# Picking first edges by products for 20 of 25 source blocks, with all edges of the last five gathered

**Profiler page.** The page is one execution under the profiler, slowest core; times in us unless marked ns, Lnnn a source line. Parts: engine busy times, 40 slices in busy tenths (PEclk is TensorE's granted clock), DMA queues, the critical chain, the costliest instruction groups (busy, mean ns, idle before and its releaser), DMA issues.

```text
span 1760.4 us, 30157 instructions
## 1 busy us (share of the span) xinstructions
PE 1355.5 (77%) x11250; PEld 1021.2 (58%) x11250; DVE 1421.1 (81%) x2879; ACT 507.2 (29%) x1074; POOL 821.5 (47%) x831
## 2 busy tenths in 40 slices
PE   0237777776799659999999994855999999989473
PEld 0137777776699526666666673433666666657341
DVE  7889999995853489888888774868998998877486
ACT  4247676772011311221221221142122222212111
POOL 3700000000240176777777773327577777777330
PEclk9968888888899879999999997976999999999787
DMA  6413333331456246877777663154687777766320
GB/s 129 127 57 131 130 149 147 133 130 75 141 169 218 74 147 207 267 244 256 245 266 248 229 219 111 58 164 149 213 261 237 267 256 259 246 219 228 138 64 27
DMA packets 126252, 309.57 MB, mean 176 GB/s; under 512 B 21744, under 2 KB 73408, under 8 KB 125742
## 3 DMA queue, kind: packets, MB, share of 16 engines
q1 hardware_dynamic: 75216, 145.00, 23.2%
q10 hardware_dynamic: 23470, 105.20, 17.5%
q0 software_dynamic: 27440, 57.77, 11.8%
HBM read 167.18 MB, written 140.75 MB: 175 GB/s over the span
## 4 chain that ended last, share of the span: by engine, by line
PE 38%; DVE 29%; issue 11%; POOL 9%; DMA 8%; ACT 3%; ACTq 1%; DVEq 0%; POOLq 0%
PE ps L1190 19%; POOL scanned L1129 7%; DMA scanned<-table,rest_idx 5%; PE ps L1305 5%; DVE scanned L1769 4%; DVE scanned L1766 3%; DVE scanned L1775 3%; PE ps L1317 3%; DVE scanned L2275 3%; DVE accs L2246 3%; PE ps L1215 2%; DVE accs L2228 2%; PE ps L1405 2%; DMA A<-counts 2%; PE ps L1278 1%
## 5 line engine op out<-in xcount | busy, mean ns | idle before, releaser
L1129 POOL DMA_INDIRECT scanned<-table,rest_idx x688 | 689.6, 1002 | 378.8 <-issue 191.1
L1190 PE MATMUL ps<-big,A 125*128 125x128 bf16 (+1 forms) x7500 | 718.1, 253 | 22.3 <-issue 11.1
L1190 PEld LDWEIGHTS ps<-big,A 125*128 125x128 bf16 x7500 | 610.6, 102 | 122.3 <-issue 15.0
L2275 DVE SCALAR_TENSOR_TENSOR scanned<-scanned,rest_neg 128x256 f32<-128x256 f32 x688 | 331.8, 482 | 45.2 <-ACT scanned L947 17.9
L1305 PE MATMUL ps<-S,big 126*128 126x500 bf16 (+1 forms) x1050 | 242.6, 368 | 40.9 <-DVE accs L2246 16.8
L947 ACT ACTIVATE scanned<-scanned 128x512 f32<-128x512 f32 x172 | 107.9, 628 | 492.8 <-DMA scanned<-table,rest_idx 492.4
L2246 DVE TENSOR_TENSOR accs<-accs,ps 128x1000 f32<-128x1000 f32 (+1 forms) x154 | 166.7, 1082 | 79.2 <-PE ps L1317 78.7
L1215 PE MATMUL ps<-scanned 128*128 128x150 bf16 x1050 | 118.3, 257 | 74.4 <-DVE scanned L1775 73.7
L1305 PEld LDWEIGHTS ps<-S,big 126*128 126x128 bf16 x1050 | 98.8, 100 | 130.3 <-DVE accs L2246 24.3
L1148 POOL IOTA Y<- 128x784 int32 x1 | 0.8, 787 | 364.9 <-DVEq L2033 364.9
L2228 DVE TENSOR_TENSOR accs<-accs,ps 128x1000 f32<-128x1000 f32 (+1 forms) x154 | 165.8, 1077 | 1.8 <-DVE sums_t L1883 1.3
(11 more groups left out here) (395 smaller groups left out, 1347.7 us busy)
## 6 DMA issues: line engine op xcount, KB each, us to landing
rest_history<-scanned SPq DMA_DIRECT2D x172, 512.0 KB, 3.8
A<-counts ACTq DMA_DIRECT2D x75, 800.0 KB
S<-picks SPq DMA_DIRECT2D x60, 640.0 KB, 6.1
picks<-S ACTq DMA_DIRECT2D x25, 800.0 KB, 3.4
counts<-A ACTq DMA_DIRECT2D x25, 800.0 KB, 3.4
scanned<-table,rest_idx POOLq DMA_INDIRECT x688
table<-Y SPq DMA_DIRECT2D x10, 320.0 KB, 2.7
S<-picks SPq DMA_DIRECT2D x10, 160.0 KB, 5.2
```

The source lines that it names most:

```text
L1129: nc.gpsimd.indirect_dma_start(out=lanes[:, r, s, 0:F], out_offset=None, in_=tables[1 + l], in_offset=bass.IndirectOffsetOnAxis(ap=rest_id ...
L1190: m = nc.tensor.matmul(acc[:, bank, 0:width], A[0:NB, slot, a, :], XS[0:NB, a, c, 0:width], start=a == 0 and c == 0, stop=a == NT - 1 and ...
L2275: v.scalar_tensor_tensor(this, last, rest_neg[:, i:i + 1], this, ALU.add, ALU.max)\
```

**Timings so far.**

- median of 3 runs: 1756.12 us (1756.08 to 1756.68)
- profiled execution, its time: 1762.14 us
- its span in the profile: 1760.4 us
- PE busy: 1355.5 us (77%)
- DVE busy: 1421.1 us (81%)
- ACT busy: 507.2 us (29%)
- POOL busy: 821.5 us (47%)
- rest rows gathered (line 1129): 688, first start 609.7 us, last 1634.4 us

**Reference program.**

```python
x = _layernorm(x + two_sage_layers(x, src, dst))
def _pna_conv(x, src, dst, deg, avg_log, W_pre, b_pre, W_post, ...):
    xi, xj = x @ W_pre[:Fin], x @ W_pre[Fin:]
    h = xi[dst] + xj[src] + b_pre
    mean = segment_sum(h, dst, N) / degc
    std = sqrt(relu(segment_sum(h * h, dst, N) / degc - mean * mean) + EPS_VAR)
    mx, mn = segment_max(h, dst, N), segment_min(h, dst, N)
    agg = concatenate([mean, mx, mn, std], axis=-1)
    out = concatenate([x, agg, agg * amp, agg * att], axis=-1) @ W_post + b_post
    return out @ W_lin + b_lin
h = relu(_layer_norm(_pna_conv(x, ...0))) + x
h = _layer_norm(_pna_conv(h, ...1)) + h
return _layernorm(x + h)
```

**Change tried.** The products pick for the first 20 source blocks alone, so that a group takes 10 slots and a layer 70. Edges from the last five source blocks are all marked as not first, join the listed edges, and a lane has 432 rows where it had 344 (a list 512 places where it had 416). The 0/1 matrices are stored 20 blocks wide. The tables that deal the sums' products over the slots are fitted to 70 slots: the fronts of consecutive blocks come two slots apart, not three, and their backs three slots behind, not four. One [128, 128] buffer shares the space of another.

```diff
-REST = 344
+REST = 432
-LIST = 416
+LIST = 512
-PAIRS = (NT + 1) // 2
+PICKED = 20
+PAIRS = (PICKED + 1) // 2
-NPART = NT // PART
+NPART = PICKED // PART
-    return range(2 * i, min(2 * i + 2, NT))
+    return range(2 * i, min(2 * i + 2, PICKED))
-PIECE0, PIECE_END, BACK = 6, NSLOT - 5, 4
+PIECE0, PIECE_END, BACK, PRODUCTS = 6, NSLOT - 5, 3, 6
+USE_PIECES = (NT * NT + PRODUCTS * NT) // (PIECE_END - PIECE0) - PRODUCTS
...
-            FRONT_SLOT[_b] = max(_s + 1, FRONT_SLOT.get(_b - 1, -3) + 3)
+            FRONT_SLOT[_b] = max(_s + 1, FRONT_SLOT.get(_b - 1, -3) + 2)
...
-        picks = nc.dram_tensor("picks", [NT, P, NT * P], BF16).ap()
+        picks = nc.dram_tensor("picks", [NT, P, PICKED * P], BF16).ap()
...
-        run_ends = sb("run_ends", [P, P])
...
-        ends_up_to = run_ends[:]
+        ends_up_to = lanem[:]
...
             link(v.tensor_scalar(same[:, 1:WIDE], taken[:, 1:WIDE], 0.0, None, ALU.not_equal))
+            link(v.scalar_tensor_tensor(same[:, 1:WIDE], highF[:, 1:WIDE], PICKED - 0.5, same[:, 1:WIDE],
+                                        ALU.is_gt, ALU.max))
...
-                v.tensor_scalar(picked[:, slot], A[:, slot].rearrange("p a d -> p (a d)"), limit[:], None,
+                v.tensor_scalar(picked[:, slot], A[:, slot, 0:PICKED].rearrange("p a d -> p (a d)"), limit[:], None,
                                 ALU.is_lt).then_inc(picks_made, 1)
...
-                elif i < PAIRS - 1:
+                elif i < PICKED // 2:
```

More of the change, by code:

```diff
@@ L78 @@
 PART = 5
-NPART = NT // PART
+NPART = PICKED // PART
+assert PICKED % PART == 0 and PICKED < NT
 RING = 3
@@ L116 @@
     _uses, _turns = _s - 2 in _fronts, _s - 1 in _fronts
-    _wide = PIECE_END - _s
-    _n = min(len(_left), 5 if _uses else -(-(len(_left) - 5 * _wide * NT // 80) * 80 // (_wide * (80 - NT))))
-    _n = len(_left) if _s == PIECE_END - 1 else max(_n, min(4, len(_left)))
+    _fronts_left = sum(_f + 2 >= _s for _f in _fronts) + NT - len(_fronts)
+    _wide = max(PIECE_END - _s - _fronts_left, 1)
+    _n = USE_PIECES if _uses else -(-(len(_left) - USE_PIECES * _fronts_left) // _wide)
+    _n = len(_left) if _s == PIECE_END - 1 else min(max(_n, 4), len(_left))
     _ahead = 0 if _uses else min(_n // 2, 2 if _turns else 4)
@@ L132 @@
 SPLIT_SLOT = {1: 2, 3: 3, 5: 4}
-SQUARE_SLOT = {0: 0, 2: 1, 4: 2, 6: 3, 7: 4}
+SQUARE_SLOT = {0: 0, 2: 1, 4: 2, 5: 3, 6: 4}
 for _s, _g in SPLIT_SLOT.items():
@@ L144 @@
 while sum(ROWS_AHEAD) + sum(ROWS_BEHIND) < REST:
-    _s = min(range(ROWS_TO), key=lambda s: (_cost[s] + 0.48 * ROWS_BEHIND[s] + 1.0 * (s >= 78), s))
+    _s = min(range(ROWS_TO), key=lambda s: (_cost[s] + 0.48 * ROWS_BEHIND[s] + 1.0 * (s >= NSLOT - 13), s))
     ROWS_BEHIND[_s] += 1
@@ L251, in gnn_kernel @@
         pick = S[:].rearrange("p (r b a d) -> p r b a d", r=RING, b=4, a=PART)
-        picked = S[:, 0:2 * NT * P].rearrange("p (s q) -> p s q", s=2)
+        picked = S[:, 0:2 * PICKED * P].rearrange("p (s q) -> p s q", s=2)
         scanned = sb("scanned", [P, max(2 * WIN * 3 * F, LANES_RING * BATCH * 2 * F)])
@@ L2251, in take_low @@
                         .then_inc(lowered, 1)
+                if i == PAIRS - 1:
                     if g == 0:
```

**After the run.** The edit cost 10.4% of the run time.

The changed kernel takes 1938.11 us (median of 8 runs, 1935.02 to 1943.20) against 1756.10 us, 1.1038 times the time before (95% interval 1.1018 to 1.1058). The forecast was 1953 us, 1925 to 1985.

What follows compares the result with a forecast made beforehand. GpSimd's back-to-back gathers were taken to bound both slot loops: 176 more at 1.28 us add 225 us, less most of 35.5 us of waits and 5 us of picking, about 195 us more, so 1953 us (1925 to 1985).

Steps and rivals of the forecast that it cites:

- The engine that sets the pace: In both loops over the slots GpSimd, issuing gathers back to back, is the pacer, though its busy share is lowest.
- The way to the other side: In the loops, the 0.30 us between gathers is slack left by PE; 432 gathers still fit, time near 1735 us.
- 35.5 us of waits: GpSimd's waits for VectorE and stores over both layers, 35.5 us, most of which would be given back.
- narrower picking: In the first phase, picking for fewer source blocks saves a fifth of 26.1 us, some 5 us.
- The price of a gather: In both loops each added gather costs GpSimd 1.28 us, so 88 more a layer, 176 in all, add 225 us.

**Why the prediction was right.**

**The main cause.** GpSimd issues the gathers of the remaining edges (128 edges, one row of every lane, to a gather) one after the other without a pause, at 0.945 us each in the median and 0.30 us between, and it sets the pace of both loops over the slots, one for each of the last two layers. The change gives it 176 more, 88 a layer, and the loops last 197 us longer by the trace (914.2 to 1111.3 us from first to last gather, both layers). With the lanes lengthened to 432 rows and only the shared buffer beside it the kernel took 1941.23 us, against 1938.11 us for the whole change and 1756 us before. With the added gathers taken out and all added scans kept it took 1787.86 us, so 150 of the 182 us go with these gathers.

**The engine that sets the pace.** The prediction took GpSimd for it although PE and VectorE were busier, because nothing released its gaps and there were few waits. That held. Taking 85 us of scans off VectorE gave 7 us; taking the products off PE while the rows stayed at 432 gave 3 us (1938.11 against 1941.23 us, and the intervals of the two ratios, 1.1018 to 1.1058 and 1.0998 to 1.1094, overlap). The same saving of products is worth 39 us with 344 rows (1757.63 to 1718.57 us in one comparison). There it counts because PE and VectorE, at 97 and 90 us in 100, were close behind GpSimd. By the traces, less work on them took some 12 us of waits and 9 us of longer gathers out of the loops, and 16 us out of the stretches behind the last gathers.

**The way to the other side.** It was that the 0.30 us between gathers might be slack left by PE, so that 432 gathers would still fit in the old loop. That fell: with PE down from 97 to 83 us in 100 the gap is 0.30 us as before, and 78 gathers pass in either case. What the 0.30 us consist of no run shows.

**The size.** The prediction added 225 us for 176 gathers at 1.28 us, and took off some 25 of 35.5 us of waits and 5 us of narrower picking, 195 us in all. The medians give 182 us. The two traces, whose executions lie 168.6 us apart, give 197 us more in the loops and 28.5 us less outside. The price of a gather was right; what was taken off was mis-sized:

- The waits. Of the 35.5 us, 59 gaps of 0.305 us were the ordinary gap before a gather, 18 us, so only some 17 us were waits. After the change 34.8 us stand over 107 gaps, all but 2 us of it ordinary, so 15 us came back and not 25. Another 14 us came from shorter gathers, which the prediction didn't have: their mean fell from 1.002 to 0.982 us, which the 688 gathers of before save too. That the two together, 29 us, are near the 25 us is luck.
- The other phases. Forecast were 5 us, and the trace has 28.5 us: 10.8 us before the first gather, and 8.0 and 9.7 us behind the last gather of each loop. Of the 10.8 us the picking accounts for 4.1 us (26.1 to 22.0 us), and some is scatter: the six traces with the narrower picking start their first gather between 597.2 and 603.0 us, the two with the wider at 603.8 and 609.7 us. What lies behind the last gathers does not come from having 70 slots, since with the longer lanes alone and 91 slots these stretches are as short. Before the change VectorE's last scan starts 14.1 and 17.1 us after the last gather of its loop, with the longer lanes 6.5 to 6.8 us after, with or without the saved products. So PE and VectorE were behind GpSimd at the end of the loops before, and with more gathers to wait for they keep up.

**What a gather's price hangs on.** At half the bytes a gather kept its 944 ns, at half the rows it took 903 ns. The Trainium skill, "Perfetto Trace Analysis", section "DMA Instruction — SWDGE (GPSIMD)", says that for a DMA issued by GpSimd the profiler's end is when the last descriptor was generated, not when the data moved. The gathers of half the bytes agree, 944 ns against 945 ns, and so does one gather of the changed kernel's trace: its row lasts 0.94 us, and its data landed 2.48 us after it started.

**What to carry to other kernels.**

Before work moves from products to gathers, count the gathers in a stretch of the trace. Where they come at one even spacing, and their gaps are one constant whoever is named as the releaser, the issuing engine is full at 75% "busy", and an added gather costs most of its spacing (here 1.12 us in the loops and 1.03 us in all, at 1.28 us), while work saved on busier engines is worth little: 3 us with the longer lanes, and 39 us where the engines were nearly level. The size to cut is then the number of gather instructions, not their bytes and hardly their rows.

**What the runs showed of the hardware that was not expected.**

An indirect gather of 64 rows took 903 ns and one of 128 rows 945 ns, both followed by the gap of 0.30 us, so that of the 1.25 us about 0.04 us hang on the second 64 rows.

Gathers that run beside a scan on VectorE are longer. In the timeline of the changed kernel's loops, the first 24 to 41 us of each left out, gathers that overlap a scan took 0.989 us on average and the others 0.951 us; in the kernel before 1.009 and 0.965 us. So VectorE's work costs GpSimd a little, which no row of waits shows: with 176 scans left out the mean fell from 0.982 to 0.974 us, 7 us over 864 gathers. Half the bytes left the mean at 0.984 us.

In the changed kernel's second loop the granted TensorE clock was 0.90 in a stretch where PE was 83% busy with gaps, and 1.00 in the same stretch before, where PE was 97% busy: it passed part of the time at the lower of the two levels, 1.2 and 2.4 GHz. The same 78 gathers passed in both stretches, so the lower clock did not set the pace there.
